# A ring of four half groups for the gathered expert rows, and a new order of the pieces

## What was changed

Rows are gathered, dotted, put through tanh and turned into coefficients by halves of a group (4 experts), as diagonals and up products were already. The buffer for rows keeps its size, and is a ring of 4 half groups in place of 2 groups. The diagonals have 2 buffers of 4 rather than one of 8. Two long VectorE pieces (`c_pick`, `b_centre`) and `e_s` are cut in two. The lists of all engines are new. The core of the diff:

```diff
-    RG = 2
     HALF = TOPK // 2
+    HALVES = 2 * GROUPS
+    RH = 4
...
-        rows = sb("rows", [P, RG, TOPK, 2 * D])
-        diag = sb("diag", [P, TOPK, P])
-        dots, tanhs, coef = (sb(x, [P, 2, TOPK]) for x in ("dots", "tanhs", "coef"))
+        rows = sb("rows", [P, RH, HALF, 2 * D])
+        diag = sb("diag", [P, 2, HALF, P])
+        dots, tanhs, coef = (sb(x, [P, 2, HALF]) for x in ("dots", "tanhs", "coef"))
...
-            def gather(g):
+            def gather(j):
                 def rows_of(n):
                     pool.wait_ge(routed, n + 1)
-                    wait(pool, rows_used, 2 * (GROUPS * n + g - RG + 1))
-                    for k in range(TOPK):
+                    wait(pool, rows_used, HALVES * n + j - RH + 1)
+                    for k in range(HALF):
...
-            def c_tanh(g):
+            def c_tanh(j):
                 def tanh(n):
-                    act.wait_ge(dotted, GROUPS * n + g + 1)
+                    act.wait_ge(dotted, HALVES * n + j + 1)
...
             def c_diag(j):
...
-                    act.wait_ge(coef_ready, GROUPS * n + g + 1)
-                    wait(act, rows_used, 2 * GROUPS * n + j - 1)
+                    act.wait_ge(coef_ready, HALVES * n + j + 1)
+                    wait(act, rows_used, HALVES * n + j - 1)
...
-            def c_dot(g):
+            def c_dot(j):
                 def dot(n):
-                    dve.wait_ge(gathered[g % RG], TOPK * 16 * (GROUPS // RG * n + g // RG + 1))
-                    for k in range(TOPK):
+                    dve.wait_ge(gathered[j % RH], HALF * 16 * (HALVES // RH * n + j // RH + 1))
+                    for k in range(HALF):
...
-                    dve.wait_ge(tanhed, GROUPS * n + g + 1)
-                    wait(dve, diag_made, 2 * (GROUPS * n + g - 1))
+                    dve.wait_ge(tanhed, HALVES * n + j + 1)
+                    wait(dve, diag_made, HALVES * n + j - 1)
```

The lists, cut to the stretches that matter most (the entry is a piece and its step offset):

```diff
     ORDER["tensor"] = [
...
-        ("c_m2", -3), ("c_m3", -3), ("c_up14", -4), ("c_up15", -4), ("c_m4", -3), ("e_o", -5), ("a_k", -1), ("c_m5", -3), ("c_m6", -3), ("c_m7", -3),
-        ("e_y", -5), ("d_hT", -4), ("e_u", -5),
...
+        ("c_up15", -4), ("b_g", -2), ("c_m3", -3), ("e_y", -5), ("a_v", -1), ("c_m4", -3), ("a_z", -1), ("c_m5", -3), ("c_y0", -3), ("c_m6", -3),
+        ("d_hT", -4), ("e_u", -5), ("c_m7", -3),
     ]
     ORDER["vector"] = [
...
-        ("a_y", -2), ("e_hT", -5), ("b_add", -3), ("c_dot6", -4), ("c_stats", -3), ("c_coef6", -4), ("e_s", -5), ("c_dot7", -4), ("c_norm", -3),
-        ("b_stats", -2), ("e_probs", -5), ("b_norm", -2), ("c_coef7", -4), ("c_s0", -3), ("c_s1", -3), ("c_s2", -3), ("c_s3", -3), ("c_pair", -3),
...
+        ("c_dot13", -3), ("b_add", -2), ("c_dot14", -3), ("c_coef13", -3), ("e_probs", -4), ("c_stats", -2), ("c_coef14", -3), ("c_dot15", -3),
+        ("c_norm", -2), ("c_coef15", -3), ("b_norm", -1), ("a_k", 0), ("c_s0", -2), ("c_s1", -2), ("c_s2", -2), ("c_s3", -2),
     ]
     ORDER["gpsimd"] = [
-        ("c_gather6", -5), ("b_root", -4), ("c_gather7", -5), ("c_rstd", -4), ("b_rstd", -3), ("c_gather0", -4), ("d_rstd", -5), ("c_gather1", -4),
-        ("c_gather2", -4), ("c_gather3", -4), ("c_gather4", -4), ("a_rstd", -1), ("c_gather5", -4), ("e_rstd", -5),
+        ("c_gather11", -5), ("c_gather12", -5), ("c_gather13", -5), ("c_gather14", -5), ("b_root", -4), ("c_gather15", -5), ("c_rstd", -4),
+        ("b_rstd", -3), ("c_gather0", -4), ("c_gather1", -4), ("d_rstd", -5), ("c_gather2", -4), ("a_rstd", -1), ("c_gather3", -4), ("c_gather4", -4),
+        ("c_gather5", -4), ("c_gather6", -4), ("c_gather7", -4), ("c_gather8", -4), ("c_gather9", -4), ("c_gather10", -4), ("e_rstd", -5),
     ]
```

More of the change, by code:

```diff
@@ L57, in first_layers @@
     ORDER["tensor"] = [
[7 rows of a table removed]
-        ("e_y", -5), ("d_hT", -4), ("e_u", -5),
[7 rows of a table added]
+        ("d_hT", -4), ("e_u", -5), ("c_m7", -3),
     ]
     ORDER["scalar"] = [
[4 rows of a table removed]
-        ("e_exp", -5), ("e_v", -5), ("a_q", -1), ("c_hT", -3), ("c_tanh7", -4), ("a_v", -1), ("b_cT", -2), ("c_q0", -3), ("c_q1", -3), ("e_cT", -4),
-        ("c_diag14", -4), ("b_hT", -2), ("c_diag15", -4), ("e_pT", -5), ("c_mtanh0", -3), ("e_o", -5), ("c_exp", -3), ("b_ln", -2), ("c_mtanh1", -3),
-        ("e_y", -5), ("c_tanh0", -3),
[5 rows of a table added]
+        ("e_v", -5), ("e_cT", -4), ("c_diag12", -4), ("e_exp", -5), ("c_tanh13", -4), ("c_diag13", -4), ("c_tanh14", -4), ("e_pT", -5), ("c_hT", -3),
@@ L75, in first_layers @@
+        ("c_diag14", -4), ("c_tanh15", -4), ("c_q0", -3), ("a_q", -1), ("c_q1", -3), ("c_diag15", -4), ("e_o", -5), ("b_cT", -2), ("b_hT", -2),
+        ("c_mtanh0", -3), ("b_ln", -2), ("a_v", -1), ("e_y", -5),
     ]
     ORDER["vector"] = [
-        ("c_coef3", -4), ("b_qk0", -3), ("b_qk1", -3), ("d_top", -5), ("b_qk2", -3), ("a_norm", -1), ("b_qk3", -3), ("c_dot4", -4), ("d_inv", -5),
-        ("c_coef4", -4), ("b_h0", -3), ("d_o", -5), ("e_stats", -5), ("b_h1", -3), ("c_dot5", -4), ("e_norm", -5), ("c_coef5", -4), ("b_centre", -3),
@@ L79, in first_layers @@
-        ("a_y", -2), ("e_hT", -5), ("b_add", -3), ("c_dot6", -4), ("c_stats", -3), ("c_coef6", -4), ("e_s", -5), ("c_dot7", -4), ("c_norm", -3),
-        ("b_stats", -2), ("e_probs", -5), ("b_norm", -2), ("c_coef7", -4), ("c_s0", -3), ("c_s1", -3), ("c_s2", -3), ("c_s3", -3), ("c_pair", -3),
-        ("c_pick", -3), ("c_m0", -3), ("c_m1", -3), ("b_g", -2), ("c_add", -4), ("a_stats", 0), ("d_stats", -4), ("c_weight", -3), ("c_m2", -3),
-        ("c_m3", -3), ("d_norm", -4), ("c_dot0", -3), ("c_m4", -3), ("a_k", -1), ("c_coef0", -3), ("b_scan", -2), ("a_z", -1), ("c_m5", -3),
@@ L83, in first_layers @@
-        ("c_dot1", -3), ("c_m6", -3), ("c_coef1", -3), ("e_mask", -4), ("d_k", -4), ("c_m7", -3), ("e_u", -5), ("b_gt", -2), ("c_dot2", -3),
-        ("c_coef2", -3), ("a_probs", -1), ("c_dot3", -3),
+        ("c_pair", -3), ("c_pick0", -3), ("c_pick1", -3), ("a_stats", 0), ("c_m0", -3), ("c_m1", -3), ("b_g", -2), ("c_add", -4), ("c_m2", -3),
+        ("c_m3", -3), ("d_stats", -4), ("c_dot0", -3), ("b_scan", -2), ("d_norm", -4), ("c_weight", -3), ("c_coef0", -3), ("c_dot1", -3), ("a_z", -1),
[8 rows of a table added]
     ]
@@ L86, in first_layers @@
     ORDER["gpsimd"] = [
-        ("c_gather6", -5), ("b_root", -4), ("c_gather7", -5), ("c_rstd", -4), ("b_rstd", -3), ("c_gather0", -4), ("d_rstd", -5), ("c_gather1", -4),
-        ("c_gather2", -4), ("c_gather3", -4), ("c_gather4", -4), ("a_rstd", -1), ("c_gather5", -4), ("e_rstd", -5),
[3 rows of a table added]
     ]
     ORDER["sync"] = [
-        ("b_ctx", -3), ("e_mask", -5), ("e_ctx", -4),
+        ("e_mask", -5), ("e_ctx", -5), ("b_ctx", -3),
     ]
@@ L102, in first_layers @@
     BANKS = 7
-    TO_ACC = [f"c_up{i}" for i in range(2 * GROUPS)] + ["c_y0", "c_y1"]
+    TO_ACC = [f"c_up{i}" for i in range(HALVES)] + ["c_y0", "c_y1"]
     PS_EVENTS = [event for event in pieces("tensor") if event[0] not in TO_ACC]
@@ L214, in first_layers @@
         routed, sm_ready, sm_exped = sem("routed"), sem("sm_ready"), sem("sm_exped")
-        gathered = [sem(f"gathered{i}") for i in range(RG)]
+        gathered = [sem(f"gathered{i}") for i in range(RH)]
         rows_used = sem("rows_used")
@@ L351, in b_root @@
                 pool.tensor_tensor(b_rstd[:, :], b_var[:, :], minus_half[:, :], ALU.pow).then_inc(b_rooted, 1)
-            def gather(g):
+            def gather(j):
                 def rows_of(n):
                     pool.wait_ge(routed, n + 1)
-                    wait(pool, rows_used, 2 * (GROUPS * n + g - RG + 1))
-                    for k in range(TOPK):
-                        pool.indirect_dma_start(rows[:, g % RG, k, :], None, dram["emb"],
-                                                bass.IndirectOffsetOnAxis(ap=expert[:, n % 2, g * TOPK + k:g * TOPK + k + 1], axis=0)).then_inc(gathered[g % RG], 16)
+                    wait(pool, rows_used, HALVES * n + j - RH + 1)
+                    for k in range(HALF):
+                        at = j * HALF + k
+                        pool.indirect_dma_start(rows[:, j % RH, k, :], None, dram["emb"],
+                                                bass.IndirectOffsetOnAxis(ap=expert[:, n % 2, at:at + 1], axis=0)).then_inc(gathered[j % RH], 16)
                 return rows_of
             do = {s + "_rstd": rstd_of(s) for s in "abcde"}
-            do.update({f"c_gather{g}": gather(g) for g in range(GROUPS)})
+            do.update({f"c_gather{j}": gather(j) for j in range(HALVES)})
             do["b_root"] = b_root
@@ L565, in c_up @@
             def c_up(j):
-                g, half = j // 2, j % 2
                 def add_rows(n):
@@ L570, in add_rows @@
                     wait(pe, c_added, n)
[L571 to L574, removed]
+                    pe.wait_ge(diag_made, HALVES * n + j + 1)
+                    for k in range(HALF):
```

(77 more changed lines are left out.)

## The program it belongs to

```
h      = layernorm(x)                              # 256 tokens x 256
q      = h @ Wq                                    # 4 heads, two halves of 64
scores = q against 128 + 128 keys per head
top 8 of each half, then the best 8 of the 64 sums # 8 experts per token and head
e      = x_index * 128 + y_index                   # expert number, at most 4095
dot    = sum(h * down_embed[e])                    # one per token, head, k
coef   = silu(dot) * softmax(score)
out    = sum(coef * up_embed[e]) + Wd(silu(h Wg) * (h Wu))
x      = x + out
```

## Baseline

| | before |
|---|---|
| median of 3 runs, us | 4409.09 |
| lowest and highest, us | 4403.03, 4411.58 |
| the profiled execution, us | 4432.27 |
| its span, us | 4430.5 |
| PE busy | 3935.2 us (89%) |
| DVE busy | 2874.0 us (65%) |
| ACT busy | 2264.8 us (51%) |
| POOL busy | 2262.0 us (51%) |
| residual adds of c, first and last | 244.7 and 1211.2 us from the start |

### One profiled run, no edit

One profiled execution on the slowest core, in us unless ns is written; L12 is line 12 of the kernel. 1 busy time (PEld: TensorE's weight loads), 2 busy tenths in 40 slices (PEclk: granted clock), 3 DMA queues, 4 the chain that ended last, 5 costly groups with the idle time before them and its releaser, 6 DMA issues. The chain is left out here.

```text
span 4430.5 us, 80904 instructions
## 1 busy us (share of the span) xinstructions
PE 3935.2 (89%) x25848; PEld 2868.9 (65%) x25848; DVE 2874.0 (65%) x9010; ACT 2264.8 (51%) x6476; POOL 2262.0 (51%) x2084
## 2 busy tenths in 40 slices
PE   7687888887658999999999999999999999999995
PEld 5565666666535666666666666666666666666664
DVE  4465655566346777776777677776777767777762
ACT  2233233322215566666666666666666656666662
POOL 1553446444435655555555555655565546555540
PEclk8798888988779999999999999999999999999998
DMA  3653446444410001000010101010010100000000
GB/s 114 152 141 98 122 122 153 108 117 123 128 67 10 7 11 40 20 26 12 11 40 16 32 11 39 17 31 12 11 36 20 31 11 18 29 31 20 6 6 24
DMA packets 137420, 224.14 MB, mean 51 GB/s; under 512 B 24656, under 2 KB 98320, under 8 KB 135440
## 3 DMA queue, kind: packets, MB, share of 16 engines
q0 software_dynamic: 40960, 134.25, 11.6%
q1 hardware_dynamic: 96016, 84.41, 6.0%
HBM read 191.39 MB, written 2.10 MB: 44 GB/s over the span
## 5 line engine op out<-in xcount | busy, mean ns | idle before, releaser
L1535 PE MATMUL pj<-l_w_qkv,l_xT 128*128 128x512 f32 x2304 | 1072.8, 602 | 18.1 <-issue 12.1
L358 POOL DMA_INDIRECT f_rows<-in_emb,f_expert x512 | 507.9, 992 | 516.2 <-DVE f_expert L1000 206.9
L1480 POOL TENSOR_TENSOR l_qk_rot<-l_qk_cos,l_qk_sin 128x512 f32<-128x512 f32 x384 | 552.8, 1439 | 416.1 <-DVE l_qk_sin L1800 369.7
L1535 PEld LDWEIGHTS pj<-l_w_qkv,l_xT 128*128 128x128 f32 x2304 | 418.3, 194 | 404.0 <-issue 388.9
L1615 PE MATMUL pj<-l_xnT,l_w 128*128 128x256 f32 x2112 | 520.7, 392 | 118.2 <-DVE l_hT L1843 108.9
L1695 ACT ACTIVATE l_probs<-l_probs,l_low 128x128 f32<-128x128 f32 x1536 | 593.8, 390 | 2.5 <-DVE l_low L1818 0.7
L1615 PEld LDWEIGHTS pj<-l_xnT,l_w 128*128 128x128 f32 x2112 | 385.0, 191 | 193.7 <-DVE l_hT L1843 120.3
L1461 POOL TENSOR_TENSOR l_rstd<-l_var_eps,l_minus_half 128x2 f32<-128x2 f32 x48 | 33.5, 697 | 932.6 <-DVE l_var_eps L1774 932.6
L1792 DVE TENSOR_REDUCE l_ss<-l_qk_sq 128x8 f32<-128x512 f32 x384 | 261.3, 681 | 358.7 <-ACT l_qk_sq L1682 198.3
L1818 DVE CUSTOM_DVE_ANT_0 l_probs<-sc,l_shut,l_r_q 128x128 f32<-128x128 f32 x1536 | 437.0, 343 | 53.3 <-PE tp L1574 39.1
L1661 ACT ACTIVATE l_qk_raw<-pj 128x512 f32<-128x512 f32 x384 | 227.3, 592 | 464.5 <-PE pj L1535 450.7
(11 more groups left out here) (312 smaller groups left out, 7427.4 us busy)
## 6 DMA issues: line engine op xcount, KB each, us to landing
l_w_qkv<-in_L_ffn_Wqkv SPq DMA_DIRECT2D x12, 1024.0 KB, 6.0
l_w<-in_ff_w SPq DMA_DIRECT2D x6, 1408.0 KB, 6.7
f_rows<-in_emb,f_expert POOLq DMA_INDIRECT x512
l_w_qkv<-in_L_ffn_Wqkv SPq DMA_DIRECT2D x12, 512.0 KB, 4.5
l_xs<-l_stream SPq DMA_DIRECT2D x48, 128.0 KB
l_w_o<-in_L_ffn_Wo SPq DMA_DIRECT2D x6, 1024.0 KB, 5.4
l_xf<-l_stream SPq DMA_DIRECT2D x48, 128.0 KB
l_xs<-l_stream SPq DMA_DIRECT2D x48, 127.0 KB
```

The source lines that it names most:

```text
L358: pool.indirect_dma_start(rows[:, g % RG, k, :], None, dram["emb"], bass.IndirectOffsetOnAxis(ap=expert[:, n % 2, g * TOPK + k:g * TOPK + ...
L1480: pool.tensor_tensor(qk_rot[:, i % ROTS, :], qk_cos[:, b, :], qk_sin[:, b, :], ALU.add).then_inc(rotated if s == 0 else pool_front, 1)
L1535: last = pe.matmul(pj[b][:, :], xT[:, k, t * P:(t + 1) * P], w_qkv[:, k, s * INNER + c * 512:s * INNER + (c + 1) * 512], start=(k == 0), s ...
```

## Timing with the edit

Change in run time: -2.3%.

The changed kernel takes 4305.95 us (median, 4304.83 to 4309.5) against 4406.06 us for the kernel before. The ratio is 0.9774, with a 95% interval of 0.976 to 0.9788: 100 us less, at the fast end of the forecast range (4300 to 4430 us), where 48 us less were forecast.

What follows compares the result with a forecast made beforehand. The prediction took a loop through the gathers and expert numbers in the first layers as the bound. Per row 138 - 8 - 1 + 3 = 132 us, 48 us less over 8 rows: 4361 us, range 4300 to 4430 us.

Steps and rivals of the forecast that it cites:

- What bounds the kernel: First layers: a loop from expert numbers through gathers, last dot product, norm and picks sets the 138.1 us row period.
- What the ring gives: GpSimd's gathers: buffers handed back a quarter at a time save 8 of 18 us waited per row.
- What the finer pieces cost: VectorE and ScalarE: extra coefficient and tanh pieces plus eight more round trips add 3 us per row.
- the way to the slower side: VectorE's tanh waits: eight round trips cost 2 us each, ring gives 10; about 4457 us, slower chance 0.19.
- The wait for e_y: TensorE's new list: seven pieces between e_y and e_u fill the 5.5 us wait; 1 us per row counted.

## Looking back

### Why the prediction was wrong

**What the main cause is.** The main cause of the measured 0.9774 is the hand-over of the gathered rows by halves of a group in both directions: dot products start when 4 rows have landed, not 8, and gathers restart when 4 rows are used up, not 8. With the work and the ring by halves but the lists of all engines left as before, the kernel took 0.9794 of the time before; with the same finer pieces but landing and release by whole groups, 0.9999; with the release alone by groups, 0.9871. So the hand-over gave (0.9999 - 0.9794) x 4390 = 90 us in all, 11.2 us in each of 8 rows. Added in this order, landing by halves gave 7.0 us and release by halves 4.2 us of them; in the other order it was not measured. With the new lists, putting the release alone back to groups gave 0.9892, and putting both back 1.0346.

**What bounds the kernel: right.** The forecast said that a row's period is a loop through the gathers, the last dot product, the norm, the picks and the next expert numbers. In the traces, the part from the norm to the expert numbers was 26.5 to 27.3 us in all kernels, while the stretch from the first to the last gather fell from 101.7 us with the hand-over by groups to 92.5 us by halves, with the same lists. A delay of 13.4 us per row on GpSimd in the changed kernel cost 75 us, 9.4 us per row, although TensorE was busy over 90% of the time between 330 and 770 us: the loop is what bounds it still.

**What the ring gives: mis-sized.** The forecast let 8 of the 18 us per row for which GpSimd waited for a free buffer go, and expected the rest to come back as other waits; no row gave the 8. By the comparisons on the chip the finer hand-over is worth 11.2 us per row. GpSimd's wait for TensorE fell by about what was forecast: with the lists of before, from 112.0 us in all by groups to 44.0 us by halves, 8.5 us per row. (Between the profiles before and after it fell by 12.3 us per row in the window from 330 to 990 us, but the profile before is of an execution 26 us above its median.) What the forecast left out is that rows are also handed over on landing. The first dot product of a row started 14.7 us behind the first gather before and 8.5 us after, so landing too makes buffers come free sooner: with it by halves and only the release by groups, the 112.0 us were already 80.5 us. And at the row's end 4 dot products follow the last landing, not 8: with the lists of before that gave another 1.3 us per row between the last gather and the norm, which no term of the sum had. The rest, 11.2 - 8.5 - 1.3 = 1.4 us, is not placed.

**What the finer pieces cost: wrong.** The forecast added 3 us per row for the extra tanh and coefficient pieces and their round trips. The pieces are there (80 of each in 660 us, at 0.16 to 0.20 us), but the kernel that had them without the finer hand-over took 0.9999 (0.999 to 1.0009) of the time before: at most 0.1%, half a microsecond per row. The round trips did not become waits for the tanh. VectorE waited 45.7 us for the tanh in the whole profile before, 37.2 us in the changed kernel, and 0.6 us in the kernel with the finer pieces, the lists of before and the hand-over by groups, in which the tanh of one half can run during the dot products of the other. That leaves nothing for the way to the slower side, which charged 2 us for each further round trip. Whether the pieces cost anything beside the finer hand-over was not measured apart; the 11.2 us are net of it.

**The wait for e_y: no gain seen.** The forecast counted 1 us for the new TensorE list. The wait of 5.5 us per row went, and one of 5.1 us per row, for the softmax of e, came in its place. The new lists as a whole are the difference between the changed kernel, 0.9774 (0.976 to 0.9788), and the one with the lists of before and the same hand-over by halves, 0.9794 (0.9774 to 0.9814): the intervals overlap, and the runs can't tell it from nothing.

**The sum.** The terms -8, -1 and +3 gave 6 us less per row, 48 us in all. Measured are 100 us, 12.5 us per row: 11.2 for the hand-over, 0 for the finer pieces, and 1.3 us that the lists may have given but that is within the intervals. Of the 6.5 us per row that were missed, 3.2 are the ring's term (11.2, not 8), 3 the cost that was not one, and 0.3 the lists'.

### What to carry to other kernels

Where a producer and a consumer share a ring of fixed size, the grain at which slots are filled and freed counts, not the size alone (here room for 16 gathers before and after): the first consumer piece waits for a full grain to land, and the first refill waits for a full grain to be used, and here both stood in the loop. Cut the grain in both directions, and put each direction back alone to see what it is worth. The extra small pieces cost nothing measurable here (0.9999), and the engine that asked for their results hardly waited for them; so price such pieces by the waits they add, not by their busy time. A list of pieces that was fitted to a fine grain can be much worse than the old list at a coarse one (1.0346 against 0.9999 here), so the two are to be changed together or measured apart.

### What the runs showed of the hardware

An indirect gather of 128 rows kept GpSimd for 0.95 us in the median, with 0.30 us to the next one. In the changed kernel the 64 gathers of a batch row are 514.1 / 8 = 64 us of busy time and 141.8 / 8 = 18 us between them (the page of the profile and the summary of the line); with 5.6 us of buffer waits and 4 us of other pieces that is the 92 us of the stretch. So nearly all that is left of it is issue on GpSimd, not waiting. The Trainium skill says under "DMA: Bandwidth & Descriptors", section "SWDGE vs HWDGE vs iDMA", that for transfers issued from GpSimd a core of that engine runs code which computes the descriptors; the trace agrees in that each gather held GpSimd for those 0.95 us.

From issue to landing a gather of the changed kernel took 3.6 us at the least, 5.8 us in the median and 11.4 us at the most:

```profile
DMA to landing us min/median/max: 3.6/5.8/11.4
```

In the traces of the six experiments the medians were 4.3 to 4.7 us.

The same page of the Trainium skill, section "Anatomy of one DMA — SWDGE (gpsimd) path", fits 2.0 us plus the bytes at 436 GB/s to a transfer on this path; for the 128 x 2 KB of a gather that would be an estimate of 2.6 us. The measured medians, 4.3 to 5.8 us, and even the least times, 3.4 to 3.6 us, are above that, and the measurement decides. Here a gather is 128 separate rows and others are in flight; which of the two makes it longer the runs do not tell.

A power on 128 x 8 numbers on GpSimd took 1.68 us in the median (1.67 to 2.26 us) as the added delay, longer than the issue of a gather, and so it is a handy delay for tests of this kind.
